# First inner tile of the feed-forward part ahead of the last evacuation, and its products between the last batch's turns

### What is the reference?

```python
# block 1: attention, then feed-forward; shifts and scales come from cond
attn = softmax(q @ k.T / sqrt(16)); x = x + (attn @ v) @ wo + bo
xn = modulate(layernorm(x, ln2_w, ln2_b), shift_f, scale_f)
x = x + gelu(xn @ w1 + b1) @ w2 + b2
# block 2: state-space layer S5 on the modulated norm, then feed-forward
y = x + gate_a * S5(modulate(layernorm(x)))
out = y + gate_ff * (gelu(modulate(layernorm(y)) @ W1 + b1) @ W2 + b2)
```

### Which lines change?

On ScalarE the Gelu pair of an inner tile becomes a function, `hidden`. For batch 0 and tile 0 it is called in the last step of the tail frame, ahead of the last quad's evacuation, behind a wait for the product that last read the part of PT where HF lies. On VectorE tile 0's difference goes ahead of the turn OT. On TensorE the frame of batch 0 follows `tail_slot`: up 2 goes ahead of OT, down 0 behind it, up 3 ahead of the second OB, and so on to slot 5, with one or two products between any two turns. No operation is added or left out.

```diff
--- before.py
+++ after.py
@@ -890,6 +890,21 @@
                         act.wait_ge(pv_done, g - 3)
                     a.activation(PTV[:, kt, j, :], bank[4 + j % 2], ACT.Exp, scale=SCALE).then_inc(exp_done, 1)
 
+            def hidden(f, layer, ft):
+
+                act.wait_ge(ffn["up_full"], FT * f + (ft + 1))
+                if positive(f) or ft >= 2:
+                    act.wait_ge(ffn["h_lo"], FT * f + (ft - 1))
+                func, b1 = ((ACT.Gelu, "b1_0"), (ACT.Gelu_apprx_tanh, "b1_1"))[layer]
+                a.activation(HF[:, ft % 2, :], bank[UP_BANK + ft % 2], func, bias=vec(b1, ft))
+                if positive(f):
+
+                    if ft < FT - 1:
+                        act.wait_ge(ffn["down_ft"], (FT - 1) * f + (ft + 2 - FT))
+                    else:
+                        act.wait_ge(ffn["down_full"], 2 * f)
+                a.activation(HH[:, ft, :], bank[UP_BANK + ft % 2], func, bias=vec(b1, ft)).then_inc(ffn["h_hi"], 1)
+
             def xnf_out(f, layer):
 
                 ln, b = (1, 3)[layer], ffn_batch(f, layer)
@@ -917,6 +932,9 @@
                         a.activation(gate[:, b_:b_ + 2, :], from_bank.rearrange("p (a n) -> p a n", a=2), ACT.Copy)\
                             .then_inc(gate_out, 1)
 
+                    if kind == "tail" and s == LAG:
+                        act.wait_ge(pv_done, 16 * B - 2)
+                        hidden(0, 0, 0)
                     done = s - LAG - 1
                     if (kind != "first" or done >= 0) and (kind != "tail" or done < 0) and done % 4 == 3:
                         q = (done // 4) % 4
@@ -946,18 +964,8 @@
                 j = f - 1
                 new_layer = isinstance(f, int) and f == B - 1
                 for ft in range(FT):
-                    act.wait_ge(n["up_full"], FT * f + (ft + 1))
-                    if positive(f) or ft >= 2:
-                        act.wait_ge(n["h_lo"], FT * f + (ft - 1))
-                    func, b1 = ((ACT.Gelu, "b1_0"), (ACT.Gelu_apprx_tanh, "b1_1"))[layer]
-                    a.activation(HF[:, ft % 2, :], bank[UP_BANK + ft % 2], func, bias=vec(b1, ft))
-                    if positive(f):
-
-                        if ft < FT - 1:
-                            act.wait_ge(n["down_ft"], (FT - 1) * f + (ft + 2 - FT))
-                        else:
-                            act.wait_ge(n["down_full"], 2 * f)
-                    a.activation(HH[:, ft, :], bank[UP_BANK + ft % 2], func, bias=vec(b1, ft)).then_inc(n["h_hi"], 1)
+                    if not (isinstance(f, int) and f == 0 and ft == 0):
+                        hidden(f, layer, ft)
                     if isinstance(f, int) and f == 0:
                         tail_hook(ft)
                     if with_s5 and ft == 2:
@@ -1213,11 +1221,9 @@
 
             def ffn_frame(f, layer, with_s5, with_next, next_s5):
                 for ft in range(FT):
-                    if isinstance(f, int) and f == 0 and ft == 0:
-                        tail_hook(0)
                     dve.wait_ge(ffn["h_hi"], FT * f + (ft + 1))
                     lo_of(HL[:, ft, :], HF[:, ft % 2, :], HH[:, ft, :]).then_inc(ffn["h_lo"], 1)
-                    if isinstance(f, int) and f == 0 and ft > 0:
+                    if isinstance(f, int) and f == 0:
                         tail_hook(ft)
                     if with_s5:
                         s5_step(f, ft)
@@ -1528,19 +1534,34 @@
                     if tt % 2 == 1:
                         op.then_inc(s5["out_full"], 1)
 
+            def tail_slot(ft):
+
+                if ft == 0:
+                    up(0, 0, 2)
+                if ft in (1, 3, 4, 5):
+                    down(0, 0, max(ft - 2, 0))
+                if 2 <= ft <= 4:
+                    up(0, 0, ft + 1)
+                for one in TAIL[LAG + 1 + ft] if ft < 5 else []:
+                    turn(*one)
+                if ft == 5:
+                    transpose_norm(norm_next(0, False), ffn["t_full"])
+                if ft >= 6:
+                    up(0, 0, ft)
+                    down(0, 0, ft - 2)
+
             def ffn_frame(f, layer, with_s5, with_next, next_s5):
                 if positive(f):
                     pe.wait_ge(xn_ready, 2 * f + (2 * B + 2))
                 for ft in range(FT):
-                    if positive(f) or ft >= 2:
-                        up(f, layer, ft)
+                    if isinstance(f, int) and f == 0:
+                        tail_slot(ft)
+                        continue
+                    up(f, layer, ft)
                     if with_s5 and ft == 4:
                         s5_inputs_pe(f - 1)
                     if ft >= 2:
                         down(f, layer, ft - 2)
-                    if isinstance(f, int) and f == 0:
-                        for one in TAIL[LAG + 1 + ft] if ft < 5 else []:
-                            turn(*one)
                     if with_s5 and ft == 2:
                         transpose_norm(norm_s5(f), s5["t_full"])
                     if with_next and ft == 5:
```

### What does the profiler show before the change?

The page is one execution under the profiler, slowest core; times in us unless marked ns, Lnnn a source line. Parts: engine busy times, 40 slices in busy tenths (PEclk is TensorE's granted clock), DMA queues, the critical chain, the costliest instruction groups (busy, mean ns, idle before and its releaser), DMA issues.

```text
span 525.3 us, 8765 instructions
## 1 busy us (share of the span) xinstructions
PE 477.9 (91%) x2866; PEld 315.7 (60%) x2866; DVE 383.5 (73%) x615; ACT 294.0 (56%) x513; POOL 154.6 (29%) x337
## 2 busy tenths in 40 slices
PE   4788799899998999999988799999999889999996
PEld 3455344334543454433423399798989678898985
DVE  3277788988788786888776454899998998847433
ACT  2323567667475664777677534745555753444351
POOL 4126476301003010475751032503122143122100
PEclk9989999999997999999999999999999989999999
DMA  8945126332143321434202230010101001101011
GB/s 311 257 115 121 43 42 149 94 67 49 52 81 81 72 49 42 81 83 82 41 2 82 57 154 2 2 41 0 40 1 41 0 2 41 41 1 40 0 40 41
DMA packets 18384, 33.35 MB, mean 63 GB/s; under 512 B 2096, under 2 KB 7856, under 8 KB 17584
## 3 DMA queue, kind: packets, MB, share of 16 engines
q1 hardware_dynamic: 18352, 32.94, 24.9%
HBM read 11.70 MB, written 2.10 MB: 26 GB/s over the span
## 4 chain that ended last, share of the span: by engine, by line
PE 69%; DVE 11%; ACT 6%; DMA 4%; issue 4%; SPq 3%; POOL 1%; DVEq 0%; ACTq 0%; POOLq 0%
PE bank L1265 47%; PE banks L1265 17%; ACT PT L891 2%; DMA PT<-PT 2%; PE banks L369 2%; DVE MX L1079 2%; PE bank L1338 1%; DVE STAT L344 1%; ACT AO L926 1%; DVE STK L1086 1%; DMA PT<-in_wmod 1%; SPq L421 1%; DMA STK<-STK 1%; PE bank L1342 1%; DVE X L1212 1%
## 5 line engine op out<-in xcount | busy, mean ns | idle before, releaser
L1265 PE MATMUL bank<-STK 128*128 128x256 f32 (+1 forms) x1024 | 203.9, 330 | 16.3 <-ACT PT L891 8.6
L1265 PEld LDWEIGHTS bank<-STK 128*128 128x128 f32 (+1 forms) x1024 | 141.0, 190 | 93.1 <-ACT PT L891 62.7
L891 ACT ACTIVATE PT<-bank 128x512 f32<-128x512 f32 x256 | 139.2, 597 | 59.1 <-PE bank L1265 57.4
L1079 DVE TENSOR_REDUCE MX<-banks 128x2 f32<-128x1024 f32 x128 | 154.9, 1221 | 20.5 <-PE banks L1265 19.7
L1265 PE MATMUL banks<-XN,STK 128*128 128x512 f32 x384 | 102.3, 405 | 1.5 <-ACT STK L960 1.0
L1265 PE MATMUL banks<-STK 64*128 64x512 f32 x256 | 97.3, 472 | 1.4 <-DMA STK<-STK 1.0
L953 ACT ACTIVATE PT<-banks,VEC_SB 128x512 f32<-128x512 f32 x64 | 44.1, 690 | 87.9 <-PE banks L1265 83.6
L1086 DVE TENSOR_TENSOR STK<-PT,STK 128x512 fp32r<-128x512 f32 (+1 forms) x68 | 50.0, 739 | 46.7 <-ACT STK L960 46.5
L1265 PEld LDWEIGHTS banks<-XN,STK 128*128 128x128 f32 x384 | 69.4, 192 | 18.3 <-ACT STK L960 4.5
L1265 PE MATMUL bank<-PT,AO 128*32 128x512 f32 x512 | 69.3, 613 | 0.0
L354 POOL TENSOR_SCALAR VE<-MV 128x4 f32<-128x4 f32 x16 | 7.8, 489 | 158.1 <-DVE MV L348 158.1
(11 more groups left out here) (127 smaller groups left out, 479.4 us busy)
## 6 DMA issues: line engine op xcount, KB each, us to landing
STK<-STK SPq DMA_DIRECT2D x64, 256.0 KB, 4.2
PT<-in_wmod SPq DMA_DIRECT2D x1, 2560.0 KB, 11.8
X<-in_x SPq DMA_DIRECT2D x4, 512.0 KB, 13.2
WRAW<-in_w SPq DMA_DIRECT2D x2, 1024.0 KB, 6.5
PT<-in_w SPq DMA_DIRECT2D x2, 1024.0 KB, 7.3
PT<-PT SPq DMA_DIRECT2D x16, 128.0 KB, 2.3
out_y<-X SPq DMA_DIRECT2D x8, 256.0 KB, 2.2
WRAW<-in_wqkv SPq DMA_DIRECT2D x1, 768.0 KB, 6.3
```

Of the source, the lines that this page charges most:

```text
L891: a.activation(PTV[:, kt, j, :], bank[4 + j % 2], ACT.Exp, scale=SCALE).then_inc(exp_done, 1)
L1079: v.reduce_max(MX[:, (s // 4) % 2, :, (s // 2) % 2, 2 * (s % 2) + half], PS1[:, 2 * half:2 * half + 2, :], AX_X).then_inc(s1_free, 1)
L1265: return nc.tensor.matmul(out_, lhsT, rhs, start=start, stop=stop, skip_group_check=True)
```

### What were the times without the change?

| Quantity | Before |
| --- | --- |
| Median of three runs | 528.53 us |
| The profiled execution: its time, its span | 527.13 us, 525.3 us |
| TensorE busy, share of the span | 477.9 us, 91% |
| VectorE busy, share of the span | 383.5 us, 73% |
| ScalarE busy, share of the span | 294.0 us, 56% |
| GpSimd busy, share of the span | 154.6 us, 29% |
| Mean granted clock of TensorE | 0.982 |

### Faster or slower?

The edit saved 1.0% of the run time.

The changed kernel took 523.79 us (median of 6 runs, 523.21 to 524.99) against 530.44 us (6 runs, 525.99 to 533.09) before: a ratio of 0.9899, with an interval of 0.9861 to 0.9938. Of 529.27 us, which 23 more runs of the kernel before gave, that is 5.3 us less, with an interval of 3.3 to 7.4. Ratios compare fast runs alone, while the means of spans and clocks further down (527.4 us before, 522.2 us after) are over all runs, among them four that lie more than 1.5% above the fastest run of their kernel; without those they would be 527.2 and 521.6 us. The profiled execution took 523.54 us instead of 527.13.

The account below looks back on a forecast made before the run. TensorE was taken as the bound where the change acts, short of work for 3.3 us. Idle time 2.01 plus low clock 1.72 gave 3.73 us, and 528.53 - 3.73 = 524.8 us, range 522.0 to 527.3.

Parts of the forecast that it names:

- The idle time: Between the last attention product and up product 2, TensorE loses 2.01 us in idle times of 0.81, 0.81 and 0.39 us.
- The clock: Right behind the idle stretch, 4.47 us at clocks 0.57 and 0.68 would take 2.75 at full clock, 1.72 us lost.
- the loads: Alternative behind the idle stretch: the low clock comes with loads filling the DMA engines; gain 2.0 us alone, 526.5 us.
- the fall follows the idle stretch: Behind the last attention product, the clock falls because TensorE idled; without idle time no fall, 1.72 us saved.
- the early Gelu lets up product 2 start: Tile 0's Gelus end before the last evacuation, so up product 2 can start at 297.4 instead of after 300.70.
- the new order covers the waits of the turns: Down 0, up 3, down 1 and up 4 lie between the turns on TensorE and leave no idle time.
- Room on ScalarE: In 4.62 us of idle ScalarE time before the evacuation, table load and both Gelus take 2.63 us, ending near 296.4.
- Passing the gain on: TensorE has work until batch 1 and the next normalization hangs on its order, so all 3.73 us reach the end.
- The way to a slower kernel: Clock falls to 0.57 in the new order through the next 13 us: 9.9 us less 2.0 gained, 536.4 us.
- within 1%: Outcome case for the whole kernel: time within 1% of before, chance 0.74.
- faster by over 1%: Outcome case for the whole kernel: more than 1% faster than before, chance 0.23.

### Why the prediction held, with a gain that was forecast too small

The main cause of the gain is that TensorE gets work in the 3.3 us in which a chain over three engines had left it mostly idle: there it lost 2.01 us in three idle times, and the clock could fall behind them (to 0.57 in the first trace). Without the idle times the mean span is 5.2 us shorter (527.4 us before, 522.2 us after). About half of that is the idle time itself and about half a clock that was higher in the mean, 0.985 for 0.980.

These windows go from the end of the last attention product to the first up product of batch 1, in traces where the clock is 1.00 all the way (stretch, length, busy PE, PEld, DVE, ACT, POOL with counts, clock, DMA share, GB/s). The rows are the kernel before in a second trace, the changed kernel without its new order on TensorE, and the changed kernel in two traces:

```profile
301.66:329.76 28.10, 26.09 (x171) 23.67 (x171) 13.72 (x29) 14.46 (x22) 7.96 (x7) 1.00 0.28 99
300.23:327.66 27.43, 25.81 (x171) 23.64 (x171) 12.09 (x28) 12.01 (x19) 7.72 (x7) 1.00 0.29 101
297.45:323.19 25.74, 25.74 (x174) 23.64 (x171) 14.00 (x28) 11.79 (x19) 8.22 (x7) 1.00 0.32 108
295.04:320.73 25.69, 25.69 (x174) 23.60 (x171) 12.77 (x28) 11.77 (x19) 8.28 (x7) 1.00 0.31 108
```

- **The idle time.** Forecast was 2.01 us. The change takes 2.4 us out of the way in the rows above. The term was right: the 2.01 us of idle time (28.10 less 26.09) are gone, and the products together are busy for 0.35 us less, for which no run shows the reason.
- **The clock.** Forecast was 1.72 us, read from one trace. In that trace the same way took 29.63 us, so its low clock cost 1.53 us there. Over the runs it is more: what the clock lacks to 1, times the span, is 10.7 us of full-clock time lost in the mean of 58 runs of the kernel before and 7.9 us in that of 18 runs after, 2.8 us less. This is the term that was most likely too small; the spread of the runs leaves 1.3 to 4.3 us, which still holds 1.72. With 2.4 us of idle time that makes the 5.2 us between the mean spans, if each lost microsecond delays the end. Among the runs of the kernel before a lost microsecond went with only 0.65 us of span, so 4.2 to 5.2 us are accounted for.
- **Where the clock's gain lies.** Between 289 and 312 us three traces with the old chain (the kernel before twice, and once with two loads held back) lost 1.7, 5.1 and 1.7 us to the low clock, and three traces with the idle times filled (the changed kernel twice, and the old chain with products that nothing reads) lost nothing. Elsewhere in the program they lost 8.0, 6.8, 8.1 and 7.8, 2.3, 11.4 us. That puts the gain at this seam as far as six traces can. But a fall behind the idle stretch cost 1.7 us at most, and the 5.1 us began ahead of it, where the change gives TensorE no other work: what of the 2.8 us goes beyond 1.7 is not shown to come from the change.
- **The two halves taken apart.** With the chain left as it was, and eight products that nothing reads in TensorE's idle times, the mean span of six runs was 524.6 us at a clock of 0.985: 2.8 us less than before (by the ratio 3.9 us, 2.5 to 5.2), without a useful operation moved. That is the clock's half alone, since from the last attention product on its trace takes 28.16 us at a clock of 1.00, as the kernel before does (28.10). The changed kernel, which puts useful products there, is another 2.4 us shorter at the same clock, which is the idle time's half.
- **What makes the clock fall.** The forecast tied it to TensorE's idle stretch and not to the loads. With two 1 MB loads held back the clock fell behind the idle stretch all the same, to 0.53 at a DMA share of 0.33, and with the idle times filled it stayed at 1.00 at a DMA share of 0.96; the loads are out. But the step "the fall follows the idle stretch" was too narrow. A second trace of the unchanged kernel has its low clock from 289.0 to 299.7 at a DMA share of 0.01, ahead of the idle stretch, in the sparse steps where TensorE waits for the exponentials, and its way from the tail frame's transposes to batch 1 is 2.51 us longer than in the first trace. One trace showed one of several places of the fall. The Trainium skill, page TensorE: Matmul & The Clock Gate, section "Part 1: The HAM clock gate (the "warmup" mystery)", says that the gate follows TensorE's recent activity, has a rate of 1.2 GHz beside the full 2.4 GHz, and that the number of slow matmuls of one kernel varies from run to run; the clocks of 0.972 to 0.993 in runs of the unchanged kernel agree.
- **Which part of the change is needed.** The forecast said that the early Gelu lets up product 2 start and that the new order covers the waits of the turns. With the new order but the Gelu behind the evacuation TensorE idled 3.39 us in one piece, and the kernel was 2.3 us slower than before (0.4 to 4.1). With the early Gelu in the old order 1.62 us of idle time stayed: of the 2.4 us above, 0.7 come with the early Gelu and 1.7 with the order on top of it (28.10, 27.43, 25.74). So the order needs the early Gelu, and the early Gelu leaves most of the idle time to the order. The kernel with the early Gelu alone was 4.1 us faster by the ratio (2.6 to 5.7, four runs) and 2.7 us by the mean spans, more than its idle time explains, at clocks that were higher in three of the four runs; whether the early Gelu alone holds the clock is not shown.
- **Room on ScalarE.** Forecast was an end of the Gelu pair near 296.4, a microsecond ahead of the evacuation; measured 296.58 and 1.00 us of idle time before the evacuation. The table load took 1.28 us, the first Gelu began 0.02 us behind it, and in the kernel before the load began 0.01 us behind the evacuation. The Trainium skill, page ScalarE: Activation LUTs, section "What ACT_TABLE_LOAD costs", gives about 1283 ns for the load and a drain of about 1380 ns with it, some 2.66 us in all. The trace agrees with the first figure; the drain does not show, and here the measurement decides.
- **Passing the gain on.** In the first traces of the two kernels batch 1's first up product starts 3.84 us earlier, and the profiled executions differ by 3.59 us; all but 0.25 us of it is there at the end. Elsewhere in the program these two traces lost nearly the same to the low clock (8.0 and 7.8 us).
- **The way to a slower kernel.** It was a clock that stays at 0.57 through the next 13 us, which costs 9.8 us and not the 9.9 that the forecast gave. It did not come: both traces of the changed kernel stand at 1.00 from the tail frame's transposes to batch 1.

The forecast of 524.8 us was 1.0 us above the measured 523.79 us, and that it came so close is in part luck. It started from 528.53 us, the median of three runs, while six runs gave 530.44 and 23 more 529.27: a start that was 0.7 to 1.9 us too low. The gain was forecast at 3.73 us and measured at 5.3 (3.3 to 7.4). The two errors have opposite effects on the time and nearly cancel. The measured ratio of 0.9899 lies on the bound between "within 1%" and "faster by over 1%", and its interval of 0.9861 to 0.9938 spans it.

Open is whether the change also makes the early falls, those that begin at 289 to 290.5, rarer. Three of the five traces with an idle stretch behind the last attention product have one, and none of the three in which it is filled; TensorE's work up to there is the same in all kernels, and eight traces cannot separate that from chance.

### What carries over to other kernels?

Where the busiest engine waits at the seam of two stages, look for an operation whose inputs are long there and whose result lets that engine run on (here one Gelu pair, moved into 4.62 us of idle ScalarE time), and then lay its products between the links of the chain. An idle time of TensorE can have two prices, itself (here 2.4 us) and the clock (here about 2.8 us); the second varies from run to run, so size it from the mean clock over many runs and not from one trace. Products that nothing reads, put into the idle times, tell the two prices apart in one experiment, if it is run often enough: that kernel's clock lay between 0.978 and 0.987 in six runs.

### What did the runs show of the hardware?

The low clock is not tied to one place of a program: two traces of the same kernel have it at 301.0 to 304.5 and at 289.0 to 299.7 us, and in the first an idle stretch of 3.30 us with 2.01 us of idle time was followed by a fall, in the second it was not. Over the eight traces the low clock also comes near 31, 60, 105, 168 and 425 us and in the last microseconds; one trace of the changed kernel has two such stretches in all, another kernel's trace eight. Each but those at the end cost 1.7 to 5.1 us of full-clock time. In slices of half a microsecond of the first trace of the kernel before, the clock reads 1.00 or 0.50 but for the edge (windows, columns as above):

```profile
300.50:301.00 0.50, 0.30 (x1) 0.30 (x2) 0.33 (x1) 0.50 (x2) 0.00 (x0) 1.00 0.82 207
301.00:301.50 0.50, 0.50 (x3) 0.37 (x2) 0.36 (x1) 0.50 (x2) 0.00 (x0) 0.59 0.95 268
301.50:302.00 0.50, 0.50 (x3) 0.41 (x2) 0.17 (x1) 0.50 (x2) 0.00 (x0) 0.50 1.49 385
...
304.00:304.50 0.50, 0.50 (x4) 0.50 (x4) 0.25 (x4) 0.50 (x2) 0.50 (x1) 0.50 0.94 393
304.50:305.00 0.50, 0.50 (x6) 0.50 (x6) 0.35 (x1) 0.11 (x1) 0.50 (x1) 1.00 1.09 459
```

So TensorE ran at 1.2 or at 2.4 GHz, and readings such as 0.57 and 0.68 of longer stretches are mixtures of the two. Work without a use can shorten a kernel: eight extra products in TensorE's idle times made it 0.7% faster (ratio 0.9927, 0.9902 to 0.9952).
